# Cross-attention's products in another order, and the last pair's products regrouped, in a decoder layer on one core

## What was changed

In words:

- **Cross-attention on PE.** Both value biases go into one call ahead of the value products (value_biases). key(new, 0, 0), a quarter of the next batch's key product, moves from ahead of score(now, 2) to ahead of less_max(now, 1). From n = 6 on, half of the projection of the batch before moves ahead of less_max(now, 2).
- **Cross-attention on DVE and ACT.** masked_out(new) moves from ahead of head_sum(old, 2, 1) to behind key_max(now, 1). x_shift is taken from DVE; ACT does the same with x_shift_of(second), three small instructions ahead of x_normal. x_rounded moves behind head_sum(now, 1, 1).
- **Self-attention.** On PE a_value(t) moves from the end of turn t to turn t + 1, behind score_rows. On ACT the copy of the values moves behind a_normal. On DVE the two shifts of the start, which wait for POOL, move behind the statistics and behind weights(2).
- **The end of the FFN.** From k = 7 on, down(k - 2, 0) stands ahead of the transpositions of tile 1: at k = 7 ahead of hidden_T(5, 1), at k = 8 ahead of the second group of idle products and of tile 1. Tile 1 of the last pair is rounded in two halves, each transposed (last_T, into two banks), copied (last_T_copy) and multiplied (last_down) by itself. down itself, with its two waits, is unchanged.

```diff
--- before.py
+++ after.py
@@ -236,6 +236,8 @@
         xT_ps = wide[:, 0].bitcast(BF16)[:, 0:2 * D].rearrange("p (a c t) -> p a c t", a=2, c=NE)
         hT_ps = wide[:, 1].bitcast(BF16).rearrange("p (c t) -> p c t", c=FF // P)
         y_ps = small[:].rearrange("p (a d) -> p a d", a=2)
+        last_T_ps = (wide[:, 1], scores[:, 3])
+        HALF_T = FF // P // 2
         y_last = (small[:, 0:D], head_out[:, 0:D])
 
         gone_T = head_out[0:KP, D:].bitcast(BF16)[:, 0:NKC * TOK]
...
-                def x_shift(p):
-                    dve.wait_ge(s["x_rstd"], p + 1)
-                    dve.scalar_tensor_tensor(out=x_shift_t[:, 2 * p:2 * p + 2], in0=x_mv[:, 2 * p:2 * p + 2, 0], scalar=-1.0,
-                                             in1=x_rstd[:, 2 * p:2 * p + 2], op0=ALU.mult, op1=ALU.mult
-                                             ).then_inc(s["x_shift"], 1)
-
...
-                        link(dve.scalar_tensor_tensor(out=r16[:, c], in0=mag[:, c], scalar=FP4_SHIFT, in1=unit_t[:, c],
-                                                      op0=ALU.max, op1=ALU.subtract))
-                        link(dve.tensor_scalar(r16[:, c], r16[:, c], FP4_MAX, -FP4_MAX, ALU.min, ALU.max))
                         dve.wait_ge(s["hT_ps"], 2 * p - 2)
-                        dve.tensor_tensor(blocks(qv[:, p % 2, c]), blocks(r16[:, c]), spread(sc8[:, p % 3, bs], HBK // 2),
-                                          ALU.mult).then_inc(s["qh"], 1)
+                        for n in range(a + 1):
+                            w, v = FF // (a + 1), HBK // 2 // (a + 1)
+                            c, bs = slice(a * FF + n * w, a * FF + (n + 1) * w), slice(a * HBK // 2 + n * v, a * HBK // 2 + (n + 1) * v)
+                            link(dve.scalar_tensor_tensor(out=r16[:, c], in0=mag[:, c], scalar=FP4_SHIFT, in1=unit_t[:, c],
+                                                          op0=ALU.max, op1=ALU.subtract))
+                            link(dve.tensor_scalar(r16[:, c], r16[:, c], FP4_MAX, -FP4_MAX, ALU.min, ALU.max))
+                            dve.tensor_tensor(blocks(qv[:, p % 2, c]), blocks(r16[:, c]), spread(sc8[:, p % 3, bs], v),
+                                              ALU.mult).then_inc(s["qh"], 1)
...
                     if t == 1:
-                        for g in (2, 3):
-                            statistics(g)
-                            shift(g)
+                        statistics(2)
+                        statistics(3)
                     if t == 2:
+                        weights(2)
+                        shift(2)
+                        shift(3)
                         value_bias()
                     if t in (XG + 4, 2 * XG + 4, 3 * XG + 4):
                         second_shift(t // XG - 2)
                     if t == B - 2:
                         masked_out(in_turn(0))
-                    weights(t)
+                    if t > 2:
+                        weights(t)
...
-                    if new:
-                        masked_out(new)
-                    if second is not None:
-                        x_shift(second)
...
+                    if new:
+                        masked_out(new)
...
+                    if now:
+                        head_sum(now, 1, 1)
                     if fourth is not None:
                         x_rounded(fourth)
                     if now:
-                        head_sum(now, 1, 1)
                         inverse(now, 1)
...
+                def last_T_copy(i):
+                    act.wait_ge(s["hT_ps"], 2 * (NPT - 1) + 2 + i)
+                    act.copy(hT[:, 1, i * HALF_T:(i + 1) * HALF_T, :].rearrange("p c t -> p (c t)"),
+                             last_T_ps[i].bitcast(BF16)[:, 0:HALF_T * P]).then_inc(s["hT"], 1)
...
-                a_values(2)
                 act.wait_ge(a_s["bv_ps"], 1)
                 act.copy(bv_row[:], a_y_ps).then_inc(a_s["bv_row"], 1)
                 a_normal(3)
+                a_values(2)
...
                         a_queries_keys(t)
-                        a_values(t)
                     if t < B - 1:
                         a_normal(t + 1)
+                    if t < B:
+                        a_values(t)
...
                     if second is not None:
+                        x_shift_of(second)
...
-                    if k >= 2:
+                    if 2 <= k <= NPT:
                         hidden_T_copy(k - 2, 1)
+                    if k > NPT:
+                        last_T_copy(0)
+                        last_T_copy(1)
...
+                def value_biases():
+                    wide_free()
+                    for m, n in ((0, 2), (1, 1)):
+                        pe.matmul(wide[0:KP, m, 0:n * D], ones[0:65, :], bv_parts[0:65, :].unsqueeze(1).to_broadcast([65, n, D]),
+                                  start=True, stop=False, skip_group_check=True)
+
                 def value(q, kc):
-                    if kc == 0:
-                        wide_free()
                     out = wide[0:KP, kc // 2, (kc % 2) * D:(kc % 2 + 1) * D]
-                    if kc != 1:
-                        both = wide[0:KP, 0] if kc == 0 else out
-                        pe.matmul(both, ones[0:65, :], bv_parts[0:65, :].unsqueeze(1).to_broadcast([65, 2 - kc // 2, D]),
-                                  start=True, stop=False, skip_group_check=True)
                     for c in range(NE):
                         last = pe.matmul(out, ctxT[:, q[1], c, kc * KP:(kc + 1) * KP], cv[:, c, :],
                                          start=False, stop=(c == NE - 1), skip_group_check=True)
                     if kc == NKC - 1:
                         last.then_inc(s["v_ps"], 1)
 
-                def project(q):
-                    b, r, _ = q
-                    wait(pe, s["oT"], b + 1)
-                    small_free()
-                    projects.n += 1
-                    for c in range(NE):
-                        last = pe.matmul(small[0:TOK, 0:D], oT[:, r, c, :], cwo[:, c, :],
-                                         start=(c == 0), stop=(c == NE - 1))
-                    last.then_inc(s["y_ps"], 1)
+                def project(q, c):
+                    b, r, _ = q
+                    if c == 0:
+                        wait(pe, s["oT"], b + 1)
+                        small_free()
+                        projects.n += 1
+                    last = pe.matmul(small[0:TOK, 0:D], oT[:, r, c, :], cwo[:, c, :],
+                                     start=(c == 0), stop=(c == NE - 1))
+                    if c == NE - 1:
+                        last.then_inc(s["y_ps"], 1)
...
+                def last_T(i):
+
+                    p = NPT - 1
+                    pe.wait_ge(s["qh"], 2 * p + 2 + i)
+                    if i == 0:
+                        pe.wait_ge(s["hT"], 2 * p + 1)
+                    else:
+                        pe.wait_ge(s["hidden"], 2 * NPT)
+                    for c in range(HALF_T):
+                        o = FF + (i * HALF_T + c) * P
+                        last = pe.transpose(last_T_ps[i].bitcast(BF16)[:, c * P:(c + 1) * P], qv[:, p % 2, o:o + P], identb[:])
+                    last.then_inc(s["hT_ps"], 1)
+
+                def last_down(i):
+                    p = NPT - 1
+                    pe.wait_ge(s["hT"], 2 * p + 2 + i)
+                    for c in range(i * HALF_T, (i + 1) * HALF_T):
+                        last = pe.matmul(y_last[1], hT[:, 1, c, :], downT[:, c, :], start=(c == 0), stop=(c == FF // P - 1))
+                    if i == 1:
+                        last.then_inc(s["d_ps"], 1)
...
                     score_rows(b)
+                    if t <= B:
+                        a_value(t - 1)
...
                     if now:
+                        value_biases()
                         value(now, 0)
...
+                    if new:
+                        key(new, 0, 0)
                     if now:
...
                         mask_T(new)
-                        key(new, 0, 0)
                     if now:
                         score(now, 2)
...
+                    if n >= 6:
+                        project(old, 0)
...
                     if old:
-                        project(old)
+                        for c in range(0 if n < 6 else 1, NE):
+                            project(old, c)
...
                     if k < NPT:
                         gate(k, 1)
+                    if k >= NPT:
+                        down(k - 2, 0)
                     if k > NPT:
                         idle_products(7, wide[:, 0], gateT[:, 0, 0:512])
-                    if k >= 2:
+                        last_T(0)
+                        last_T(1)
+                        last_down(0)
+                        last_down(1)
+                    if 2 <= k <= NPT:
                         hidden_T(k - 2, 1)
                     if k < NPT:
                         idle_products(6 if k >= 2 else 0, wide[:, 0], gateT[:, 0, 0:512])
```

(3 more changed lines are left out.)

7 lines of the change are left out of this document (3 added, 4 removed).

## What the kernel has to compute

```python
x = x + _L0_attn_ref(_layernorm(x), ...)                 # self-attention, 16 heads of 16, softmax over keys
x = x + _L0_xattn_ref(_layernorm(x), ctx, ctx, mask, ...)# softmax over the heads (axis=1), 375 context rows
x = x + _L0_ffn_ref(_layernorm(x), ...)                  # gate, up and down, inputs and weights rounded to 4-bit blocks

energy = jnp.einsum('bhqd,bhkd->bhqk', Q, K) / scale
energy = jnp.where(mask == 0, NEG_INF, energy)
attention = jax.nn.softmax(energy, axis=1)
x = jnp.einsum('bhqk,bhkd->bhqd', attention, V)

gate_out = nvfp4_linear(x, gate_w, s_in[0])
up_out = nvfp4_linear(x, up_w, s_in[0])
hidden = jax.nn.silu(gate_out) * up_out
return nvfp4_linear(hidden, down_w, s_in_down[0])        # hidden is rounded in blocks of 16 before this product
```

## Where the time went without the edit

| | us |
|---|---|
| median of 3 runs (lowest to highest) | 605.13 (604.84 to 606.75) |
| the profiled execution | 601.83 |
| its span (first to last instruction) | 600.1 |

### One profiled run, no edit

The page is one execution under the profiler, slowest core; times in us unless marked ns, Lnnn a source line. Parts: engine busy times, 40 slices in busy tenths (PEclk is TensorE's granted clock), DMA queues, the critical chain, the costliest instruction groups (busy, mean ns, idle before and its releaser), DMA issues. The chain is left out here.

```text
span 600.1 us, 14852 instructions
## 1 busy us (share of the span) xinstructions
PE 533.0 (89%) x6166; PEld 381.3 (64%) x6166; DVE 515.0 (86%) x673; ACT 333.5 (56%) x569; POOL 339.8 (57%) x262
## 2 busy tenths in 40 slices
PE   7889999999899999999999999998999678787856
PEld 6667777777567777777667666766676343343433
DVE  5787889898888887898888898888899998999996
ACT  4655776676465555655665656555565544454431
POOL 3201423333257567757978879768789765565530
PEclk9999999999999999999999999999999898999978
DMA  8910000000110100110011101100100000000011
GB/s 212 312 42 3 2 3 3 2 2 4 37 38 1 47 17 29 47 46 19 29 46 46 31 18 46 46 23 25 46 9 10 2 16 1 0 19 19 18 35 36
DMA packets 16645, 20.78 MB, mean 35 GB/s; under 512 B 2821, under 2 KB 14322, under 8 KB 16578
## 3 DMA queue, kind: packets, MB, share of 16 engines
q1 hardware_dynamic: 14800, 19.18, 10.7%
q10 hardware_dynamic: 1778, 0.66, 0.5%
HBM read 16.16 MB, written 1.84 MB: 30 GB/s over the span
## 5 line engine op out<-in xcount | busy, mean ns | idle before, releaser
L419 POOL TENSOR_TENSOR work<-work,rden 125x1792 f32<-125x1792 f32 x48 | 172.2, 3588 | 3.8
L998 ACT ACTIVATE work<-scores 125x896 f32<-125x896 f32 x96 | 88.8, 982 | 94.4 <-PE scores L1398 93.1
L708 DVE TENSOR_REDUCE negmax<-scores 125x112 bf16<-125x1792 f32 x48 | 97.2, 2024 | 26.3 <-PE scores L1388 25.5
L716 DVE TENSOR_REDUCE den<-work 125x56 f32<-125x896 f32 x96 | 102.1, 1064 | 9.0 <-ACT work L998 8.5
L417 POOL TENSOR_TENSOR rden<-rden,stays 125x112 f32<-125x112 f32 x48 | 22.0, 458 | 77.1 <-DVE rden L721 77.0
L1398 PE MATMUL scores<-negmax,identb 125*125 125x448 bf16 x192 | 46.7, 366 | 17.2 <-DVE negmax L708 14.4
L1388 PE MATMUL scores<-qz,kT 32*125 32x224 f32 x768 | 49.8, 373 | 1.9 <-ACT work L998 1.1
L1424 PE MATMUL head_out<-work,v 125*32 125x112 f32 x1536 | 48.5, 265 | 0.1
L1495 PE MATMUL wide<-ctxT,ck 128*128 128x375 f32 x128 | 48.4, 499 | 0.0
L1509 PE MATMUL wide<-cv,ctxT 128*125 128x256 f32 x192 | 46.8, 379 | 0.0
L621 DVE TENSOR_REDUCE a_mpad<-scores 112x8 bf16<-112x896 f32 x32 | 33.5, 1092 | 15.4 <-PE scores L1290 15.1
(11 more groups left out here) (237 smaller groups left out, 1159.4 us busy)
## 6 DMA issues: line engine op xcount, KB each, us to landing
ctx_sb<-in_ctx SPq DMA_DIRECT2D x16, 375.0 KB
mask_sb<-in_mask_Bx1xSxS_if SPq DMA_DIRECT2D x16, 164.1 KB, 5.5
xsx<-in_x SPq DMA_DIRECT2D x4, 448.0 KB, 10.0
out_x<-ores SPq DMA_DIRECT2D x6, 256.0 KB, 2.2
a_raw_w<-in_L_ffn_gate_w SPq DMA_DIRECT2D x1, 1024.0 KB, 6.7
a_raw_w<-in_L_ffn_up_w SPq DMA_DIRECT2D x1, 1024.0 KB, 10.1
a_raw_w<-in_L_ffn_down_w SPq DMA_DIRECT2D x1, 1024.0 KB, 12.1
xt<-xsx SPq DMA_DIRECT2D x4, 112.0 KB, 2.2
```

Source lines behind the costliest of these rows:

```text
L419: pool.tensor_tensor(ex2[0:KP, kc], ex2[0:KP, kc], over, ALU.mult).then_inc(s["prob"], 1)
L708: dve.tensor_reduce(negmax[0:KP, :], scores[0:KP, :, 0:4 * TOK].rearrange("p j (h t) -> p t j h", h=4), AX.XY, ALU.max, negate=True).then_ ...
L716: link(dve.tensor_reduce(den[0:KP, kc, half], ex2[0:KP, kc, :, half, :].rearrange("p g t s -> p t g s"), AX.XY, ALU.add))
L998: act.activation(ex2[0:KP, kc, 4 * i:4 * i + 4].rearrange("p (j m) t s -> p j m s t", m=NE), scores[0:KP, 2 * i:2 * i + 2, 0:4 * TOK].rear ...
```

## Timing with the edit

The edit saved 1.1% of the run time.

The changed kernel takes 598.65 us (median of four runs, 597.52 to 599.93), the kernel before 605.07 beside it (604.84 to 606.75). The ratio is 0.9889, with a 95% interval of 0.9862 to 0.9916: faster by 1.1%. Times are medians; ratios are taken from means. The profiled execution went from 600.1 to 595.8 us of span, -4.3 where the sum of the prediction had -3.8.

The account below looks back on a forecast made before the run. PE was taken as nearly full in cross-attention, with too little work ahead of less_max; gains of 6.8, 2.7 and 0.6 less 6.3 lost gave -3.8, so 601.83 became 598.0, plus 3.3 made 601.3 us, range 596.5 to 605.

Parts of the forecast that it names:

- I carry the difference over: Whole kernel: the median's 3.3 us above the profiled execution was added to the predicted 598.0, giving 601.3.
- Cross-attention, plain batches: PE work moved ahead of less_max fills idle time: 0.7 us a batch from batch 6, 6.8 gained in sum.
- Cross-attention, DVE: The four waits of the shift for POOL leave DVE, and masked_out moves: net 2.7 us gained (1.5 to 3.5).
- x_rounded, "nothing": Cross-attention on DVE: x_rounded behind head_sum delays no sum and leaves inverse where it was, so no gain.
- Self-attention, start: DVE no longer stands in two waits for POOL, PE's wait of 2.99 shrinks: 2.5 us gained (2.2 to 2.7).
- Self-attention, turns: a_value's new place lengthens the path to ACT's copy: +0.13 us a turn, 1.6 lost over 12, 0.3 in turn 16.
- The end: End of the FFN: down products taken ahead wait for outputs, and halves add instructions: 6.3 us lost (4.6 to 7.2).
- the mixed case of the prediction: Last stretch from down(6, 0): 6.65 us taken, between 5.0 (upper clock level from the fillers on) and 7.6; +3.1.
- the lower level throughout: Last stretch from down(6, 0) all at the lower clock level: 7.6 us, with 0.9 less of a gain in all.
- POOL did not take over: Rival, cross-attention: POOL's later multiply stalls PE behind prob in every batch, plain batches' 6.8 gone, 608.1 us; 12%.
- Self-attention did not gain its gap: Rival: the copy does not bind the query product, 12 turns gain 0.39 each, 4.7, without the 1.6 loss: 595.0; 6%.
- The tail did not do its job: Rival, end of the FFN: output(5) is not in the way, halving saves 1.9 instead of costing 6.3: 593.1; 6%.

Follow-up runs that it names:

- second trace: Trace of the changed kernel with the end of the FFN and the self-attention turns as before, x_rounded in its new place; 587.76 us, ratio 0.9745.

## Afterwards

### Why the prediction came out right

**Time.** 601.3 was 2.7 us too high, inside the range. The sum itself was 0.5 off (-3.8 against -4.3), and that is luck. I had 1.3 too much of a gain for the priced moves in cross-attention and 1.6 too much for self-attention. Against that stand 3.1 of gain that I had at nothing (x_rounded, below) and 0.3 less of a loss at the end. The rest is the step "I carry the difference over": I took the 3.3 us between the profiled execution and the median as a constant of the kernel. For the changed kernel it is 598.65 - 597.52 = 1.1. Part of the 3.3 was very likely the clock that falls in some executions behind the wait of turn 3, and the change removes that wait: filling it gave 1.6 us, with 0.4 to 2.7 in the interval, of the 2.2 in question. Part may be chance: later sets of runs of the kernel before had medians of 603.3 to 604.0, 1.5 to 2.2 above its profiled execution and not 3.3.

**Cross-attention, plain batches.** The mechanism holds: the gap ahead of less_max was where work was wanted. The size was 0.7 and is 0.58 (0.46 to 0.49 in batches 2 to 4, where I had 0.4). It is split otherwise than I said. I had 0.1, 0.4 and 0.3 for the three steps; they are 0.09, 0.37 and 0.12 in batch 8, and the run without the key shows that the three can't be added: by itself, what is left gains nothing there.

**Cross-attention, DVE.** Predicted 2.7, measured 2.5 when undone.

**x_rounded, "nothing".** This is the term that failed. With the other moves in place it is worth 2.1 us in the 47 steps and 2.8 in the timed medians. I looked for what waits for the instruction, and not for what runs beside it on POOL. The sum hides it: without it cross-attention gains 8.2 by the trace (312.01 against 304.83 with the rounding back, less 1.0 for the last batch's step, 7.06 there at a low clock), where I had 9.5. Nor had I priced the stretch behind the last key maximum, which is 1.0 shorter: the rounding there takes 0.69 instead of 1.67, again beside POOL. That this is the move's doing is argued: in the run with the old place it took 0.75, but PE was late there at a low clock.

**Self-attention, start.** Predicted 2.5; 3.0 in the profile and 4.7 timed, with the clock.

**Self-attention, turns.** Predicted +0.13 a turn and 0.3 in turn 16, 1.9 in all; measured +0.27 a turn and 3.5 us for the whole. The gap changed its owner as I said. The mis-sized term is the path from score_rows to the copy: I counted 0.96 for the value product, its distance to the next product in the old place. In the new place 107.30 - 106.25 = 1.05 go by. And the exponentials end at 103.26 + 1.72 = 104.98 while score_rows starts at 105.13, 0.15 later where I had 0.09. The two, 0.09 and 0.06, are the missing 0.14 to 0.01.

**The end.** Predicted 2.7 + 0.45 + 3.1, measured 2.7 (the add at 577.10 is 6.43 behind the inverse scales, before 3.78), 0.45 and 2.9. Behind the wait of 4.70 us down(6, 0) ran at 1.87 / 8 = 0.23 a product, the lower level; the last products, behind the idle work, ran at 1.10 / 8 = 0.14, the upper one for most of them. The Trainium skill ("TensorE: Matmul & The Clock Gate", Part 1) has the reduced clock as the default after idleness, until sustained work lifts it. The trace agrees with that for down(6, 0), and with the mixed case of the prediction for the rest; the lower level throughout, 0.9 us more, did not come. But behind the 2.99 us of turn 3 the clock stayed at 1.00 in the profile before, so a wait alone does not settle it.

**The rivals.** None came. POOL did not take over: the plain batches kept their gain, and PE's idle time for the probabilities is 0.5 us in all of cross-attention. Self-attention did not gain its gap: turns are 8.85. The tail did not do its job: down(6, 0) waited 4.70 for output(5).

### What to carry to other kernels

Work that PE does anyway belongs ahead of the product that waits for another engine, as the key quarter here. Moved ahead of something that others wait for, as the down products here, it hands its own wait on to them. Price a move of a DVE instruction also by what POOL does beside it. Don't take the difference between one profile and the timed median for a constant: a wait of PE such as the 3 us here can cost more in the median than one profile shows.

### What the runs showed of the hardware

The granted clock behind a wait of PE is not the same in every execution. Behind 3.0 us in turn 3 it stayed at 1.00 in one profile and was 0.56 in another, of two kernels that are alike up to the end of the FFN. Behind 1.9 us in the last batch it was 1.00 and 0.67 in two profiles of one kernel. The falls cost 3.0 and 1.0 us there. Two more were seen behind waits of no more than 1.1 us. Filled with idle products, the wait in turn 3 cost 1.6 us less in the mean; at the end of the FFN filling the waits brought nothing that could be measured.

A DVE operation on 128x512 elements, with two inputs and a bf16 output (x_rounded's first, L770, or L774 in the kernel before), took 0.69 us alone and up to 1.86 when it started while POOL's multiply of 125x1792 elements was under way. What it took longer was the rest of that multiply, less 0.14 to 0.16 us: a rest of 0.30, 1.09, 1.13 and 1.31 us gave 0.84, 1.63, 1.67 and 1.86. The other way round, POOL's multiply of 128x448 elements (L427) took 0.93 us alone and 1.38 when L770 had 0.59 to go as it started (443.05, batch 14, second trace): again the rest less 0.14. So one that starts while the other is under way seems to wait for its end; the waits do not show as idle time but as longer instructions.
